# Repeating the zeroing matmuls of the accumulating banks between the feed-forward layers and at the experts

## What was changed

Between the feed-forward layers the zeroing of banks 4 to 7 is issued four times in place of once (16 matmuls in place of 4). At the experts the zeroing of banks 4 and 5 moves behind the first gate and up products and is issued four times (8 matmuls in place of 2); it is issued four times again (8 more) between the transposes of the second batch and the first down product; and the zeroing of banks 6 and 7, which stays where it was, is issued five times more (10 more) ahead of the second down product. That is 36 matmuls of 128 x 512 more in all. No wait is added or removed, and every bank is zero again after each repetition.

```diff
         pe.wait_ge(s["zeroed"], 1)
-        for w in range(4):
-            last = mm(PS[:, 4 + w, :], zero, LNH[:, 0, 0:512], start=True, stop=False, skip_group_check=True)
+        for n in range(4):
+            for w in range(4):
+                last = mm(PS[:, 4 + w, :], zero, LNH[:, 0, 0:512], start=True, stop=False, skip_group_check=True)
         pe.wait_ge(s["f_lo"], 2 * MT)
...
-        zero_banks(4)
-        zero_banks(5)
         gate_up(0, 0, 0, 0)
+        for n in range(4):
+            zero_banks(4)
+            zero_banks(5)
         pe.wait_ge(s["x_att"], 4 + 4 * NG1)
         ln_turn(4 * NB + 2, LN_BANKS[1], late1)
+        for n in range(4):
+            zero_banks(4)
+            zero_banks(5)
         down(0, 0, 0, 0)
         router(1)
         zero_banks(6)
...
         pe.wait_ge(s["gate_sig"], 1)
         gate_up(1, 0, 0, 1)
         gate_up(2, 1, 1, 0)
+        for n in range(5):
+            zero_banks(6)
+            zero_banks(7)
         down(1, 0, 0, 1)
         gate_up(3, 1, 1, 1)
         down(2, 1, 1, 0)
```

## The program it belongs to

```python
def _L0_ffn_ref(x, k0, k1, k2, s0, s1, s2):       # features 1024, 1024, 256; weights are +1 or -1
    h = jnp.concatenate([x, -x], axis=-1)
    h = jax.nn.relu(s0 * _conn_dense(k0, h)) * 2
    h = jax.nn.relu(s1 * _conn_dense(k1, h)) * 2
    return s2 * _conn_dense(k2, h)

def _L1_ffn_ref(hidden_states, gate_w, gate_bias, w1, w2, w3, ws1, ws2, ws3):
    x = hidden_states.reshape(-1, h)              # 16 experts of width 192, top 4 of 2 groups of 4
    tidx, tw = _route(x, gate_w, gate_bias)       # sigmoid scores, group top-k, top-k, weights
    combine = jnp.zeros((n, E), x.dtype).at[jnp.arange(n)[:, None], tidx].add(tw)
    hact = jax.nn.silu(jnp.einsum('nh,eih->nei', x, w1)) * jnp.einsum('nh,eih->nei', x, w3) * combine[:, :, None]
    y = jnp.einsum('nei,ehi->nh', hact, w2)
    shared = jnp.einsum('ni,hi->nh', jax.nn.silu(x @ ws1.T) * (x @ ws3.T), ws2)
    return (y + shared).reshape(b, s, h)

x = x + jnp.tanh(g_xattn[0]) * _L0_xattn_ref(ctx_768, _layernorm(x), ...)
x = x + jnp.tanh(g_ffn[0]) * _L0_ffn_ref(_layernorm(x), ...)
x = x + jnp.tanh(g_xattn[1]) * _L1_xattn_ref(_layernorm(x), ctx_768, ...)
x = x + jnp.tanh(g_ffn[1]) * _L1_ffn_ref(_layernorm(x), ...)
```

## Baseline

| | |
|---|---|
| median of 3 runs | 1206.12 us (1204.16 to 1210.72) |
| profiled execution | 1207.47 us, its span 1205.6 us |
| TensorE matmul busy | 1083.3 us (90%), 6824 matmuls |
| VectorE busy | 867.0 us (72%) |
| ScalarE busy | 696.9 us (58%) |
| mean granted TensorE clock over the span | 0.967 of full |
| line 274 (all products of the feed-forward layers and the gate and up products) | 631.9 us busy, 2728 matmuls |
| zeroing matmuls, lines 806 and 934 | 4 from 321.2 us, 2 from 957.4 us, 2 from 969.3 us |

### One profiled run, no edit

How to read it: one execution, slowest core, us unless ns; L and a number is a source line. 1 busy time by engine, 2 the same in 40 slices (tenths; PEclk the granted TensorE clock), 3 DMA queues, 4 the chain that set the end, 5 groups by cost and what they waited for, 6 DMA issues and landing times. The chain is left out here.

```text
span 1205.6 us, 20215 instructions
## 1 busy us (share of the span) xinstructions
PE 1083.3 (90%) x6824; PEld 948.7 (79%) x6824; DVE 867.0 (72%) x1485; ACT 696.9 (58%) x1269; POOL 275.4 (23%) x292
## 2 busy tenths in 40 slices
PE   1869988898799789999989999899999879999998
PEld 1758877687588668898978888788978767888887
DVE  6689956898422588888969888788888664555555
ACT  2467756675622468777767777687777422323222
POOL 5050004100146310402040201202020212343441
PEclk9889989899899989999999999999999989999999
DMA  5000000001111000000100010000000004443432
GB/s 156 1 5 1 1 2 1 1 2 64 46 51 34 8 1 2 1 2 2 36 3 1 1 36 1 3 2 1 28 1 1 27 5 121 112 115 98 122 103 72
DMA packets 18046, 38.18 MB, mean 32 GB/s; under 512 B 3777, under 2 KB 10049, under 8 KB 17441
## 3 DMA queue, kind: packets, MB, share of 16 engines
q1 hardware_dynamic: 17952, 37.01, 10.5%
HBM read 35.76 MB, written 1.25 MB: 31 GB/s over the span
## 5 line engine op out<-in xcount | busy, mean ns | idle before, releaser
L274 PE MATMUL PS<-R 128*128 128x512 f32 (+2 forms) x2728 | 631.9, 377 | 50.7 <-issue 15.6
L274 PEld LDWEIGHTS PS<-R 128*128 128x128 f32 x2728 | 461.2, 196 | 129.7 <-issue 23.8
L1316 DVE TENSOR_TENSOR R<-PS,R 128x512 fp32r<-128x512 f32 x352 | 224.4, 682 | 38.4 <-ACT R L1046 37.4
L1046 ACT ACTIVATE R<-PS 128x512 fp32r<-128x512 f32 x352 | 191.1, 596 | 82.0 <-PE PS L618 81.5
L1020 ACT ACTIVATE FA<-PS,nmax 128x1024 f32<-128x1024 f32 (+1 forms) x160 | 192.4, 1202 | 37.5 <-DVE nmax L1305 26.8
L629 PE MATMUL PS<-R 128*128 128x256 f32 x1408 | 203.2, 290 | 8.9 <-DVE FB L1324 8.6
L618 PE MATMUL PS<-eye,FA 128*128 128x128 f32 x1408 | 189.3, 279 | 11.5 <-ACT FA L1020 5.0
L618 PEld LDWEIGHTS PS<-eye,FA 128*128 128x128 f32 x1408 | 164.5, 143 | 44.2 <-DVE R L1316 11.2
L629 PEld LDWEIGHTS PS<-R 128*128 128x128 f32 x1408 | 179.1, 190 | 16.4 <-issue 12.9
L1305 DVE TENSOR_REDUCE nmax<-PS 128x1 f32<-128x1024 f32 x128 | 155.7, 1220 | 44.3 <-PE PS L274 26.2
L429 POOL TENSOR_SCALAR R<-R 64x512 fp32r<-64x512 f32 x40 | 26.0, 650 | 348.2 <-ACT R L1167 287.8
(11 more groups left out here) (163 smaller groups left out, 981.4 us busy)
## 6 DMA issues: line engine op xcount, KB each, us to landing
FB<-comb SPq DMA_DIRECT2D x48, 256.0 KB, 3.8
wst<-we_in SPq DMA_DIRECT2D x26, 384.0 KB, 4.0
wst<-w_in SPq DMA_DIRECT2D x4, 1024.0 KB, 4.8
wst<-w_in SPq DMA_DIRECT2D x3, 512.0 KB, 6.5
x<-x_in SPq DMA_DIRECT2D x2, 512.0 KB, 5.8
FB<-ctxT_in SPq DMA_DIRECT2D x2, 512.0 KB, 4.5
FB<-k_in SPq DMA_DIRECT2D x8, 128.0 KB, 2.0
FB<-ctxT_in SPq DMA_DIRECT2D x4, 256.0 KB, 4.0
```

The lines of the kernel that those rows point to most:

```text
L274: last = mm(out, a, b, start=(n == 0), stop=(n == len(passes) - 1), skip_group_check=skip)
L1046: a_(L.pt[0][:, (u // 2) % 2, 4 * g_:4 * g_ + 4, (u % 2) * P:(u % 2) * P + P], L.turn(u, g_).rearrange("p (t n) -> p t n", t=4), ACT.Copy) ...
L1316: inc(v.tensor_tensor(lo, turned, hi.bitcast(F32), ALU.subtract), "p_lo")
```

## Forecast, written ahead of the run

TensorE's waits for VectorE and the lower clock behind them were taken as the cost. From 1206.1 us, 1.6 (second feed-forward layer) and 1.2 (experts, 1.4 less 0.2 overrun) come off: 1203.3 us, range 1199.5 to 1207.5.

## Timing with the edit

The kernel needs nearly the same time, 0.32% less.

The kernel after takes 1202.86 us (median of 10 runs, 1201.1 to 1204.16), the kernel before 1206.41 us (median of 10 runs, 1204.16 to 1210.72). The ratio is 0.9968, with a 95% interval of 0.9953 to 0.9983: 3.5 us less, or 0.3%. The profiled execution took 1203.31 us with a span of 1201.4 us, 4.2 us less than the span before. Its mean granted clock is 0.970 (before 0.967), and TensorE is busy for 1087.1 us where it was busy for 1083.3.

What follows compares the result with a forecast made beforehand.

Steps and rivals of the forecast that it cites:

- a higher clock behind filled waits: Where TensorE waits for VectorE, at the feed-forward layers and experts: zeroing matmuls in the waits keep the clock up behind them.
- nearly all fills lie in idle time: At 0.23 us each, added matmuls take 2.75 of the 2.98 us wait, 1.4 of 1.73, 1.8 of 1.65, 2.3 of 2.57.
- The overrun of 0.2 us: Around the second batch's transposes: eight added matmuls take 1.8 us in a wait of 1.65, an overrun of about 0.2 us.
- the second feed-forward layer returns 1.6 us: Second feed-forward layer: its 32 matmuls go from 8.92 to 7.3 us at full pace, and all 1.6 us count.
- the twelve products behind the second batch's router shrink from 4.42 to 2.75 us: At the experts: the first gate and up products behind the router stand in the chain and reach the full clock.
- The term of 1.4 us: Gain counted for the products behind the router, as VectorE's routing steps may become the limit; the 0.2 us overrun comes off.
- the low stretch behind the second down product's wait is off the path: Behind 979.66 us: routing on VectorE and the DMA of its weights set job 4's start, so nothing is counted.

## Afterwards

### Why the prediction was right, and where its steps were wrong

The prediction was 1203.3 us, within 0.5% of before; measured were 1202.86 us, 3.5 us less than the kernel before beside it. Its mechanism, a higher clock behind filled waits, is what most of the traces show. That the size came out right is partly luck: 1.6 us were counted at a place where no gain could be measured, and nothing at a place that the traces put at 1.05 us.

- **The main cause.** The gain is made at the experts. With the fills at the experts alone the kernel took 1203.06 us against 1206.06 us (ratio 0.9964, 0.9946 to 0.9982); with the fill between the feed-forward layers alone it took 1206.14 us (1.000, 0.998 to 1.002). What the expert fills buy is TensorE's clock behind the waits. The granted clock, averaged over all the timed runs of a kernel, is 0.9730 with them alone and 0.9705 with the whole change, against 0.9673 before and 0.9672 with the feed-forward fill alone. The sixteen around the second batch's transposes give the larger part by the traces. Alone they took 1205.24 us (0.9979, 0.9961 to 0.9996) at a mean clock of 0.9692, and in their trace the 24 gate and up products behind the router take 5.72 us in place of 7.29.

- **The step that nearly all fills lie in idle time: right.** The waits of 2.98, 1.73, 1.65 and 2.57 us shrank to 0.26, 0.38, 0 and 0.32 us, and the products behind the fills came at most 0.03 us later (from the zeroing to the second layer 4.06 us in place of 4.05, from the transposes to the down products 2.75 in place of 2.72). The overrun of 0.2 us that was counted against the gain did not come.

- **The step that the second feed-forward layer returns 1.6 us and, since TensorE works without a pause behind it, all of it counts: the failed step.** The 32 matmuls went from 8.92 to 7.57 us at a granted clock of 1.00, so the mechanism was right and the size near. But TensorE does pause behind that layer: it waits 2.2 us for VectorE ahead of the next projections. In both traces with this fill the clock was low there (0.66 from 405 to 410 us; 5.94 and 5.92 us for 25 matmuls that took 4.62 before), which took back 1.0 of the 1.2 us by which the projections of the whole change start earlier than before. The fill did not bring the low stretch: three of the six traces without it have it too. So the fill's gain may count in some executions; with this fill alone no gain showed in the time, in an interval of 2.4 us either way. What decides in which executions the clock falls there stays open. The Trainium skill ("TensorE: Matmul & The Clock Gate", section "What's actually happening") says that the gate does not start over with the kernel, and that where it changes differs from run to run. The traces agree: the first low stretch of six executions, in a pause of TensorE ahead of everything that the change touches, began between 30.2 and 32.2 us after the first instruction.

- **The step that the twelve products behind the second batch's router shrink from 4.42 to 2.75 us: right in two traces of three.** With the same sixteen fills the 24 products there, of which the twelve are the first, took 5.72 us in two executions, and from the transposes to the first masked comparison of the routing it was 11.98 us in place of 13.54. In the execution of the whole change they took 7.31 us: the low clock (0.68 from 970 to 975 us) came in although TensorE had worked without a pause from 963.11 us. The term of 1.4 us was 1.57 us where it was paid, and not paid every time.

- **The step that the low stretch behind the second down product's wait is off the path and counts for nothing: wrong, by 1.05 us in the traces.** TensorE's products there are off the path, but their ends start GpSimd's splits of the next weights into a high and a low part, and those met two steps of the routing, VectorE's choice of the experts, which is on the path: eight comparisons of 128 x 64 took 1.71 us in place of 1.17, and a 128 x 128 multiplication of 0.30 us took 1.13. With the ten fills ahead of that down product the splits fall elsewhere, and the routing takes 12.27 us in place of 13.3, in all three traces that have them; the four traces without them in which GpSimd runs freely have 13.3 to 13.4. With GpSimd's splits held back until the routing is done, and no fill at all, it took 11.96 us: the splits are the cause, not TensorE's earlier end. The Trainium skill ("SBUF — State Buffer", section "Who interferes with whom") states that a VectorE instruction with both inputs in SBUF contends with a GpSimd instruction that reads SBUF. The two steps that grew are of that kind, and the trace with the splits held back agrees: there they took 1.17 and 0.29 us. No timed run shows the 1.05 us by itself.

What stays open: the two parts at the experts sum to 1.57 + 1.05 = 2.6 us by the traces. The time of all expert fills lies 2.2 to 6.5 us below before, which holds that sum, but the ten alone measured 1206.71 us (1.0005, 0.9984 to 1.0026), an interval that holds both their 1.05 us and nothing. The single pair of traces before and after, 4.2 us apart, would have misled: 3.0 us of it are the chosen weights' way over the DMAs (1.38) and the clock of one later job (1.60), which vary between executions without regard to the fills.

### What to carry to other kernels

Filling TensorE's waits with harmless matmuls can pay where a low clock behind the wait is on the path: here 1.57 us behind the router, in two traces of three. Ask whether a wait behind the gain has a low stretch of its own, as at the projections here, where in one pair of traces 1.0 of 1.2 us went again. Look up what an off-path engine's end starts: here a faster TensorE moved GpSimd's work off VectorE's critical steps. And where the clock falls at other places in each execution, read a piece in several traces before crediting it, or its absence, to the change.

### What the runs showed of the hardware that was not expected

- A busy TensorE can fall to the low clock: from 950 to 957 us of the traces before and after it was busy for 6.78 and 6.93 of 7 us, with 24 router matmuls of 16 columns and then others of 256 columns, at a granted clock of 0.76.
- One trace has a far longer low stretch behind a slightly longer wait. With the wait ahead of the transposes at 2.21 in place of 1.73 us, the clock was 0.53 over the 14 us from 963 us, and the stretch up to the first masked comparison took 3.7 us longer (17.26 in place of 13.54 us). The mean granted clock over that kernel's timed runs was 0.9647, against 0.9678 of the kernel before on the same chip. That the 0.48 us made the difference is not shown.
- Matmuls with zeros as weights in a wait went along with the full clock: from 321 to 327 us, with 16 of them in place of 4, it was 1.00 in place of 0.81.
- A GpSimd split of weights can lengthen a far smaller step of VectorE: one of 128 x 4 took 0.65 us beside it, in place of 0.17.
